# Attention front reordered and expert dispatch rebuilt in a one-core transformer layer with sixteen experts

## The edit

Front: the product of Wv and Wo is made before the projections; its turn and `Pv` follow between them; six projections stand ahead of the first scores, and the other six are spread over the first two tiles. Four of the last projections use banks 5 and 4. The residual rows are computed in tiles 1, 2 and 3 of attention, from a table `rest` that already has the bias in it, so GpSimd's three additions to `hrow` are gone. Dispatch: the repeated rows are those of the first tile of a sequence, the short store goes first; the bias of the logits is added by TensorE; the order in a group of four takes three VectorE operations in place of eight; ScalarE makes 25 of the 40 one-hot rows (the first 20 and the last 5) and VectorE 15; three expert loads and the load of `pick` go behind the stores of the shares.

```diff
-ROW_BATCH, ACT_ROWS = 5, 15
+ROW_BATCH, ACT_ROWS, DVE_ROWS = 5, 20, 15
-FREE_SOON = 8
-QK_BANKS = (1, 2, 0, 6, 7, 3, 5, 6, 7, 5, 7, 5)
-FIRST_QK, EARLY_QK = 8, 6
+QK_BANKS = (1, 2, 0, 6, 7, 3, 5, 4, 5, 4, 5, 4)
+EARLY_QK = 6
-HROW_BANKS = (3, 4, 5)
+HROW_BANK = 7
+HROW_AT = {1: 0, 2: 1, 3: 2}
...
 # SyncE: stores and loads
+                sp.dma_start(table[first:first + SHORT, cols], source[0:SHORT, b * TB, :]).then_inc(s[arrived], 16)
+                sp.dma_start(table[first + SHORT:first + CB, cols].rearrange("(t p) n -> p t n", p=RT),
+                             source[:, b * TB + 1:(b + 1) * TB, :]).then_inc(s[arrived], 16)
...
             sp.wait_ge(s["vw_saved"], 3)
+            sp.wait_ge(s["hrow_saved"], 3)
             load_experts(0, FREE_EARLY)
             store_rows(0)
             sp.wait_ge(s["pv_done"], NT)
             store_rows(1)
-            load_experts(FREE_EARLY, FREE_SOON)
             store_shares(0)
             store_shares(1)
-            sp.dma_start(pick, d["pick"]).then_inc(s["pick_in"], 16)
             sp.wait_ge(s["logit_done"], len(TURNS))
             sp.wait_ge(s["tab_in"], 16 * 10)
             sp.wait_ge(s["h2_in"], 16 * (2 * B + 1))
             sp.wait_ge(xg_in[1], 16)
-            load_experts(FREE_SOON, E)
+            load_experts(FREE_EARLY, E)
+            sp.dma_start(pick, d["pick"]).then_inc(s["pick_in"], 16)
...
 # GpSimd
+            pool.tensor_copy(rest[:, :], table[:, :]).then_inc(s["rest_set"], 1)
+            pool.tensor_tensor(rest[0:BF, :], table[0:BF, :], bo[0:BF, :], ALU.add).then_inc(s["rest_set"], 1)
...
-                pool.tensor_tensor(hb[:, ts, :], hrow[:, ts, :], bo2[:, :].unsqueeze(1).to_broadcast([RT, n, D]), ALU.add)\
-                    .then_inc(s["hb_ready"], 1)
...
 # ScalarE
-            act.activation(std1[:, 0:1], eps[:, :], ACT.Silu)
+            far_rows(0, 0)
+            route_exponentials(1)
+            near_rows(0, 0)
+            for n in range(1, ACT_ROWS // ROW_BATCH):
+                far_rows(n, n * ROW_BATCH)
+                near_rows(n, n * ROW_BATCH)
+            last_rows = ACT_ROWS + DVE_ROWS
+            far_rows(ACT_ROWS // ROW_BATCH, last_rows)
+            near_rows(ACT_ROWS // ROW_BATCH, last_rows)
+            act.activation(std1[:, 0:1], eps[:, :], ACT.Silu)
...
 # TensorE
-            residual_rows(0)
+            pe.wait_ge(s["wv_in"], 32)
+            wv_times_wo(0, VC // 2)
             pe.wait_ge(s["away_ready"], 1)
             pe.transpose(ps[:, 0, 0:112], away[:, :], eye[0:112, 0:112]).then_inc(s["away_done"], 1)
-            residual_rows(1)
+            pe.wait_ge(s["wv2_in"], 32)
+            wv_times_wo(VC // 2, VC // 2 + 3)
...
+            wv_times_wo(VC // 2 + 3, VC).then_inc(s["wvo_done"], 1)
...
+            for i in range(3):
+                project(i)
+            turn_wvo()
+            for i in range(3, EARLY_QK):
+                project(i)
+            pe.wait_ge(s["wvo_saved"], 2)
+            mm(ps[0:112, WVO_BANK, 0:D], awayT[:, :], wvo[:, :], start=True, stop=True).then_inc(s["pv_made"], 1)
+            project(6)
             pe.wait_ge(s["qklo_done"], EARLY_QK)
             scores(0)
-            turn_wvo()
+            project(7)
+            values(0)
+            values(1)
+            scores(1)
             project(8)
             project(9)
-            scores(1)
...
             for t in range(NT):
                 if t >= 2:
                     times_values(t - 2)
                 if t + 2 < NT:
                     scores(t + 2)
+                if t == 0:
+                    project(10)
+                    project(11)
+                    pe.wait_ge(s["qklo_done"], len(PROJECTIONS))
...
+                if t in HROW_AT:
+                    residual_rows(HROW_AT[t])
...
 # VectorE: order in a group (route_order)
-                for w, off in wins:
-                    last = dve.tensor_tensor(w[:, gs, off:4], lg[:, gs, 0:4 - off], lg[:, gs, off:4], ALU.is_ge)
-                link(last)
-                for (w, off), o in zip(wins, (rank, part2, part3)):
-                    last = dve.tensor_tensor(o[:, gs, :], w[:, gs, 0:4], w[:, gs, off:off + 4], ALU.subtract)
-                link(last)
-                link(dve.tensor_tensor(rank[:, gs, :], rank[:, gs, :], part2[:, gs, :], ALU.add))
-                link(dve.tensor_tensor(rank[:, gs, :], rank[:, gs, :], part3[:, gs, :], ALU.add))
+                link(dve.tensor_tensor(ahead[:, :, :, 0:4], sliding(padded[:, gs, :], 0, 1),
+                                       lg[:, gs, :].unsqueeze(2).to_broadcast([RT, n, 3, 4]), ALU.is_ge))
+                link(dve.tensor_tensor(margin[:, :, :, :], ahead[:, :, :, 0:4],
+                                       sliding(ahead.rearrange("p g k e -> p g (k e)"), 3, 7), ALU.subtract))
+                link(dve.tensor_reduce(rank[:, gs, :], margin.rearrange("p g k e -> p g e k"), X, ALU.add))
...
 # VectorE: one-hot rows, one call behind spread_code(1) in place of one before find_places(1) and one behind spread_code(1)
-            def spread_rows(b, first):
+            def spread_rows():
...
-                for i in range(first, K * TB, ROW_BATCH):
+                for i in range(ACT_ROWS, ACT_ROWS + DVE_ROWS, ROW_BATCH):
```

More of the change, by code:

```diff
@@ L126, in row_start @@
 def row_start(t):
-    return t // TB * CB + min(t % TB * RT, CB - RT)
+    return t // TB * CB + max(t % TB * RT - TWICE, 0)
 def key_span(j):
@@ L183, in dispatch_constants @@
     tile = np.arange(NT * (1 + G)) // (1 + G)
-    again = (tile % TB == TB - 1)[None, :] & (p < TWICE)[:, None]
+    again = (tile % TB == 0)[None, :] & (p >= SHORT)[:, None]
     k[:, KD_VALID:KD_VALID + NT * (1 + G)] = np.where(again, 0.0, 1.0)
@@ L243, in build, with sliding @@
         NG = NT * (1 + G)
[L244 to L249, removed]
+        pr, rank, top2, rn, margin, padded, ahead = carve(region_b[:, 2 * 6 * RT:], *[(RT, NG * 4)] * 4, (RT, NG // B * 12),
+                                                          (RT, NG * 7), (RT, NG // B * 24))
+        padded = padded.rearrange("p (g e) -> p g e", e=7)
+        lg = padded[:, :, 3:7]
+        pr, rank, top2, rn = (r.rearrange("p (g e) -> p g e", e=4) for r in (pr, rank, top2, rn))
+        ahead = ahead.rearrange("p (g k e) -> p g k e", k=3, e=8)
+        margin = margin.rearrange("p (g k e) -> p g k e", k=3, e=4)
+        def sliding(row, at, step):
+            return bass.AP(row.tensor, row.offset + at, [list(row.ap[0]), list(row.ap[1]), [step, 3], [1, 4]])
         slot_rows, slot_first = carve(region_a, (RT, NT * K * SL // 2), (RT, NT * K * E))
@@ L356, in build @@
         part = front("part", [112, 2])
+        rest = front("rest", [112, D])
         away = front("away", [112, D])
@@ L549, in _ @@
             pool.tensor_copy(before[:, :], kd[0:RT, KD_BEFORE:KD_BEFORE + SL]).then_inc(s["masks_set"], 1)
-            for w, off in wins:
[L552 to L561, removed]
-                pool.tensor_tensor(hb[:, ts, :], hrow[:, ts, :], bo2[:, :].unsqueeze(1).to_broadcast([RT, n, D]), ALU.add)\
-                    .then_inc(s["hb_ready"], 1)
+            pool.memset(padded[:, :, :], -3.0e38).then_inc(s["wins_set"], 1)
+            pool.memset(ahead[:, :, :, :], 1.0).then_inc(s["wins_set"], 1)
             def add_residual(t):
                 pool.wait_ge(s["attended_ready"], t + 1)
-                pool.wait_ge(s["hb_ready"], t // 4 + 1)
-                pool.tensor_tensor(h2row[:, t, :], attended[:, t % 2, :], hb[:, t, :], ALU.add).then_inc(s["h2_ready"], 1)
+                pool.wait_ge(s["hrow_saved"], t // 4 + 1)
+                pool.tensor_tensor(h2row[:, t, :], attended[:, t % 2, :], hrow[:, t, :], ALU.add).then_inc(s["h2_ready"], 1)
             def normalize(t):
@@ L691, in _ @@
             act.activation(awayT[:, :], ps[:, 0, 0:112], ACT.Copy).then_inc(s["away_saved"], 1)
+            act.wait_ge(s["lexp_done"], 2)
+            act.activation(lexp[:, :], ldot[:, :], ACT.Exp).then_inc(s["lexp_done"], 1)
             act.wait_ge(s["pqk_done"], 1)
@@ L704, in high_qk @@
                                bias=bqk[:, part:part + 1]).then_inc(s["qkhi_done"], 1)
[L706 to L711, removed]
             act.wait_ge(s["wvo_done"], 1)
             act.activation(wvoT[:, :], ps[:, WVO_BANK, 0:D + 1], ACT.Copy).then_inc(s["wvoT_saved"], 1)
[L714 to L717, removed]
+            for i in range(4):
+                high_qk(i)
+            act.wait_ge(s["wvo_turned"], 1)
+            act.activation(wvo[:, :], ps[:, WVO_BANK, 256:256 + D], ACT.Copy).then_inc(s["wvo_saved"], 1)
+            act.activation(bvo[:, :], ps[0:RT, WVO_BANK, 384:384 + D], ACT.Copy).then_inc(s["wvo_saved"], 1)
+            for i in range(4, EARLY_QK):
+                high_qk(i)
+            act.wait_ge(s["pv_made"], 1)
+            act.activation(Pv[:, :], ps[0:112, WVO_BANK, 0:D], ACT.Copy, scale=-1.0).then_inc(s["pv_kept"], 1)
             def save_values(g):
@@ L754, in route_exponentials @@
```

(122 more changed lines are left out.)

46 lines of the change are left out of this document (19 added, 27 removed).

## What the kernel has to compute

```python
h = tok_embedding(x)                       # 89 columns by id, 39 from a windowed spectrum by frame
n = layernorm(h)
Q1, Q2, K1, K2 = split(n @ Wqkv + bqkv, 4) # 64 columns each
a = softmax(Q1 @ K1.T * s) - lam * softmax(Q2 @ K2.T * s)
h = h + (a @ (n @ Wv + bv)) @ Wo + bo      # Wv is 128 x 2048, Wo is 2048 x 128
n = layernorm(h)
tw = routing_weights(n)                    # groups: top 2 of 4; in each group: top 2 of 4 experts; cut at 0.9
h = h + sum(tw[:, e] * ((silu(n @ W1[e]) * (n @ W3[e])) @ W2[e]) for e in range(16))
```

## Where the time went without the edit

| what | before |
|---|---|
| median of the runs | 264.09 us (263.63 to 264.78) |
| profiled execution | 263.54 us, its span 261.7 us |
| busy share of TensorE, VectorE, ScalarE, GpSimd | 88%, 58%, 51%, 49% |
| share of the chain that ended last: TensorE, SyncE's queue, VectorE | 73%, 8%, 7% |
| five one-hot rows on ScalarE (lines 796 and 800) | 1.55 + 0.83 us |
| TensorE's granted clock from 80 to 90 us, from 95 to 105 us, and behind that | 0.50, 0.50, 0.99 of full |
| TensorE busy in the 157 us from 105 us on | 152.22 us |

### One profiled run, no edit

The page is one execution under the profiler, slowest core; times in us unless marked ns, Lnnn a source line. Parts: engine busy times, 40 slices in busy tenths (PEclk is TensorE's granted clock), DMA queues, the critical chain, the costliest instruction groups (busy, mean ns, idle before and its releaser), DMA issues.

```text
span 261.7 us, 5660 instructions
## 1 busy us (share of the span) xinstructions
PE 229.6 (88%) x1890; PEld 215.9 (82%) x1890; DVE 151.4 (58%) x436; ACT 133.5 (51%) x267; POOL 128.4 (49%) x181
## 2 busy tenths in 40 slices
PE   7889877999645663999999999999999999999993
PEld 2665756999634652999999999999999999999993
DVE  5766369799699994275344324446545444454471
ACT  4725487598623900233223275666665666763033
POOL 3050004077664334767667667767667676542000
PEclk9999999799995575799999999999999999999999
DMA  6999300950211936899251211111211141100988
GB/s 181 337 333 301 84 0 1 362 242 15 56 26 49 331 67 163 317 404 385 58 150 54 56 43 55 55 46 54 56 44 55 54 140 46 45 33 21 258 259 227
DMA packets 19179, 35.74 MB, mean 137 GB/s; under 512 B 3742, under 2 KB 11855, under 8 KB 18928
## 3 DMA queue, kind: packets, MB, share of 16 engines
q1 hardware_dynamic: 16072, 28.81, 33.4%
q0 software_dynamic: 3008, 6.56, 8.2%
q10 hardware_dynamic: 72, 0.02, 0.0%
HBM read 26.71 MB, written 8.66 MB: 135 GB/s over the span
## 4 chain that ended last, share of the span: by engine, by line
PE 73%; SPq 8%; DVE 7%; ACT 4%; DMA 4%; issue 3%; POOL 1%; DVEq 0%; ACTq 0%; POOLq 0%
PE ps L1113 17%; PE ps L1119 17%; PE ps L1134 16%; SPq L463 6%; PE ps L997 4%; PE ps L1194 3%; PE ps L912 2%; PE ps L1099 2%; PE ps L1167 2%; DMA x2tab_dram<-tw 2%; PE ps L885 2%; DVE region_a L1312 2%; PE ps L918 1%; PE ps L1024 1%; PE ps L962 1%
## 5 line engine op out<-in xcount | busy, mean ns | idle before, releaser
L1553 DVE TENSOR_TENSOR hT<-sil,ps 128x512 f32<-128x512 f32 x48 | 33.0, 687 | 71.0 <-ACT sil L814 47.4
L638 POOL DMA_INDIRECT yk_dram<-yg,to x46 | 46.8, 1017 | 31.9 <-DVE yg L1568 29.8
L632 POOL DMA_INDIRECT xg<-x2tab_dram,idx x48 | 46.6, 971 | 20.8 <-issue 14.3
L1134 PE MATMUL ps<-wall,hT 128*128 (+1 forms) x384 | 51.1, 276 | 0.4 <-DVE hT L1553 0.4
L1134 PEld LDWEIGHTS ps<-wall,hT 128*128 128x128 f32 x384 | 46.7, 192 | 0.6 <-issue 0.6
L821 ACT ACTIVATE w_up<-wall 128x1024 f32 x32 | 33.8, 1057 | 12.7 <-issue 12.7
L807 ACT ACTIVATE xTb<-ps 128x128 f32<-128x128 f32 x48 | 13.3, 277 | 51.9 <-PE ps L1099 51.8
L814 ACT ACTIVATE sil<-ps 128x512 f32<-128x512 f32 x48 | 28.1, 584 | 11.4 <-PE ps L1113 11.4
L1113 PE MATMUL ps<-xTb,w_up 128*128 128x128 f32 x256 | 33.8, 275 | 0.0
L1119 PE MATMUL ps<-xTb,w_up 128*128 128x128 f32 x256 | 33.8, 275 | 0.0
L1119 PEld LDWEIGHTS ps<-xTb,w_up 128*128 128x128 f32 x256 | 31.2, 192 | 0.0
(11 more groups left out here) (247 smaller groups left out, 393.3 us busy)
## 6 DMA issues: line engine op xcount, KB each, us to landing
wall<-in_wexp_dram SPq DMA_DIRECT2D x16, 768.0 KB, 7.7
region_b<-yk_dram SPq DMA_DIRECT2D x6, 448.0 KB, 5.5
yk_dram<-blank SPq DMA_DIRECT2D x8, 280.0 KB
out_dram<-wall SPq DMA_DIRECT2D x8, 256.0 KB, 2.5
ids_wide<-in_ids_dram SPq DMA_DIRECT2D x1, 1792.0 KB, 11.9
wvx<-in_wvx_dram SPq DMA_DIRECT2D x2, 516.0 KB, 8.4
wo<-in_wo_dram SPq DMA_DIRECT2D x2, 512.0 KB, 7.4
region_b<-in_pick_dram SPq DMA_DIRECT2D x1, 896.0 KB, 5.4
```

What stands on the lines that cost most here:

```text
L632: pool.indirect_dma_start(xg[:, b % NG8, :], None, x2tab, bass.IndirectOffsetOnAxis(idx[:, b:b + 1], 0))\
L638: pool.indirect_dma_start(yk_dram, bass.IndirectOffsetOnAxis(to[:, b:b + 1], 0), yg[:, b % 4, :], None)\
L1134: last = mm(ps[:, 4 + b % 2, 0:D], hT[:, b % 2, c * SL:(c + 1) * SL], w[:, c * D:(c + 1) * D], start=c == 0, stop=c == HC - 1)
L1553: dve.tensor_tensor(hT[:, b % 2, :], sil[:, b % 2, :], ps[:, 2 + b % 2, :], ALU.mult).then_inc(s["gate_done"], 1)
```

## Expected

Bounds: the chain to the first gather (stores of shares behind expert loads, then the list) and the front before the first scores. 6.5 + 3.7 = 10.2 us off, nothing behind the gather taking it back: 253.8 us, between 249.8 and 257.8.

## Measured

Run time went down by 2.8%.

| what | before | after |
|---|---|---|
| median of the executions | 264.14 us (263.63 to 264.78) | 257.39 us (254.56 to 257.93) |
| ratio | | 0.9722, 95% interval 0.9648 to 0.9796 |
| profiled execution, its span | 263.54 us, 261.7 us | 257.51 us, 255.7 us |
| first gather starts (chain of waits) | 100.68 us | 94.61 us |

The median before is of four executions here; the fourth, 264.19 us, moves it from 264.09 to 264.14. Ratios are ratios of means, and they leave out the one execution that was over 1.5% above the fastest of its kernel (264.94 us, with the loads put back).

The account below looks back on a forecast made before the run.

Parts of the forecast that it names:

- the store of shares behind the loads: Before the first gather, SyncE's queue: store issues in 8.27 us behind three expert loads; moved back, last store lands near 93 us.
- The dispatch, put at 6.5 us: Stretch before the first gather: earlier store and earlier list start the gather 6 to 7 us earlier, called 6.5.
- the front's 3.7 us: Stretch before and in attention: 3.5 us from earlier scores plus 1.2 from GpSimd's additions, less about 1 for residual rows.
- The order of a group with its bias: VectorE's path to the list: eight ordering operations become three, an estimated 1.1 us with the bias addition for each half.
- the 4.66 us alone: Last store of shares: with its 4.66 us, from shares ready near 88 us, it lands near 93 us.
- the earlier scores: Product of Wv and Wo leaves the front; first scores start near 28 us instead of 32.15, counted as 3.5 us.
- GpSimd's additions that no longer run beside VectorE: GpSimd's additions beside a slow 1.32 us ratio on VectorE go, worth 1.2 us.
- residual rows in attention: Residual rows computed inside attention cost about 1 us of TensorE and ScalarE.
- The risk that was named: Eleven loads crowd the gathers, experts 4 and 5 arrive late; a 12 us stall gives 266 us; slower had 0.02.

## Looking back

### Why the prediction was right in direction and range, and its gain half as large again as the measured one

The measured time, 257.39 us against 264.14 us before (ratio 0.9722, interval 0.9648 to 0.9796), lies inside the range of 249.8 to 257.8 us and near its upper end; the forecast was 253.8 us (264.09 less 10.2 is 253.9), and 6.75 us came where 10.2 were forecast. That it lies inside is partly luck: the changed kernel has two levels of time, 257.9 and 255.2 us on average, the slower one is just outside the range, and nothing in the forecast told which level an execution takes.

**The main cause of the gain: the stores of the shares no longer wait behind three expert loads.** The forecast said that the store of shares behind the loads sets the first gather, and that moving the loads and `pick` (a load of 896 KB that VectorE needs later) back frees it. That step held. With only the three loads and `pick` moved (and VectorE's wait for `pick` at batch 20), the kernel before took 259.01 us beside 263.76, ratio 0.9827 (0.9801 to 0.9853), which is 4.5 us off in the mean; its gather started at 96.47 us in place of 100.68. With the whole change but the loads and `pick` put back it took 263.57 us beside 263.49, ratio 0.9964 (0.9909 to 1.0020). So without the move nothing can be measured in the median, and with it alone about 60% of the gain are there. Inside the changed kernel the move is worth more, 5.6 to 5.7 us at either level of the clock: 260.83 against 255.2 us at the high one (a single execution against the mean of five), 263.6 against 257.9 us at the low one.

**The dispatch, put at 6.5 us, gave 5.5.** From the start of the last tile's residual to the first gather it took 25.78 us before (74.90 to 100.68), and 20.28 and 20.30 us in two profiles of the changed kernel (74.33 to 94.61, 72.30 to 92.60). The forecast had the shares near 88 us, the last store landed near 93 us and the list ready near 93.3 us, all this before it took the front's 3.7 us off as well. The measured 88.03, 93.75 and 93.1 us look like hits, but they already have 0.57 us of the front's lead in them. Three things were mis-sized. The order of a group with its bias, put at 1.1 us less for each half, saved about 0.6 us of VectorE in the second half: the three operations run from 81.58 to 83.44 us, 1.86 us, against 2.2 us for the eight of before (83.00 to 85.20), and 0.3 us of bias addition went. The bias did not vanish either. It became one-row products on TensorE, and two groups of them stand in the chain with 0.50 us each, at half clock; the forecast had no term for that. And the short store, which now goes ahead of the long one, takes 0.94 us to issue between the shares and the 4.7 us to landing; the forecast counted the 4.66 us alone. The rest of the difference was not isolated by a run. Beyond the moved loads, list and front together are worth the step from a ratio of 0.9827 to 0.9725, about 1.0% or 2.7 us.

**The term that was wrong: 3.7 us from the front.** The forecast counted 3.5 us from the earlier scores, 1.2 us from GpSimd's additions that no longer run beside VectorE, less 1 us for residual rows in attention. Up to the product of tile 7 with the values this came true or more: the first scores started at 28.32 us (28 forecast, 32.15 before), the slow 1.32 us ratio took 0.22 us (1.1 us less, 1.2 forecast), and the product of tile 7 with the values started at 65.18 us against 69.24 us, 4.06 us earlier. Part of that was a gain the forecast did not name: the kernel before ran its first product with the values at the half clock, in 1.99 us, and the changed one in 1.09 us. The last tile's residual then started 0.57 us earlier only. The granted clock had fallen to 0.50 at about 65 us, where before it fell at about 77 us, and the three products in the chain took 2.13, 2.48 and 2.45 us in place of 1.18, 1.36 and 1.33: 3.2 us of the lead. The forecast assumed that TensorE runs attention's end at the clock it had before. The front alone, with the old ordering operations, one-hot rows and loads, took 264.52 us beside 263.49 us, ratio 1.0026 (0.9978 to 1.0074): no gain.

That the clock does this, and no wait of VectorE or GpSimd, is shown by the changed kernel itself: from the product of tile 7 to the last residual it took 9.15 us in the profile with the half clock and 5.96 us in the one with the full clock, and the three products (2.13, 2.48 and 2.45 us against 1.18, 1.36 and 1.31) account for all 3.2 us between them. Ten executions of it fall on two levels: five at a mean granted clock of 0.933 to 0.940 with 257.9 us on average, five at 0.960 to 0.964 with 255.2 us. In the profile of the second kind the gather started at 92.60 us, 2.0 us earlier than in the other. Nine small products of no use, put into TensorE's gaps (about 2 us in all), went with a clock of 0.955 or above in six of six executions, 255.20 to 257.09 us, and with a median of 255.87 us that was no better than the changed kernel's 255.66 beside it; thirty of them kept the clock at 0.954 or above in four of four, but took 259.81 us, since each group of six stood 1.34 us in the chain. The Trainium skill, "TensorE: Matmul & The Clock Gate", section "What's actually happening", says that the gate has two levels, 1.2 and 2.4 GHz, and goes by how busy the array has been; the rows agree in the two levels (0.50 and 1.00). The busy time of TensorE just ahead does not tell the two profiles apart: from 62 to 66 us it was 2.96 us where the clock fell at 65 us, and 2.84 us where it held until about 75 us.

**Where the missing 3.6 us are (257.39 against 253.8 us).** 2.2 us lie between the measured median and the faster level, 255.2 us on average, and 1.4 us between that level and the forecast. Even there the residual of the last tile leads by 2.6 us (72.30 against 74.90), not by 3.7, and the dispatch gives 5.5 us, not 6.5. The product of tile 7 started at 66.34 us in that profile, 1.2 us later than in the other. The two differ from the first 20 us on, as the 32 products of Wv and Wo show (shortest, median, longest ns, first and last start). The slower kind of execution:

```profile
L905 PE MATMUL ps<-wvx,wo x32: 272/276/554, 14.3 to 20.3; 128*128 128x129 f32 x32
```

and the faster kind:

```profile
L905 PE MATMUL ps<-wvx,wo x32: 272/422/555, 14.3 to 21.5; 128*128 128x129 f32 x32
```

More of these products took twice as long in the second, so the projections began 1.2 us later there. The same pairing holds in two further profiles: with the front alone these products started last at 20.4 us and the clock fell at 65 us, with the loads put back they started last at 21.6 us and it fell at about 75 us. So in these four profiles the execution that lost the clock late had lost more at the start. Whether the later start is what keeps the clock was not tested, and why it falls where it does in one execution and not in the next stays open.

**The risk that was named** (eleven loads behind the gather make experts 4 and 5 late) did not come: TensorE has no idle time in front of the expert products in the page after, and the time from gather to end is the same, 161.0 us before (261.7 less 100.68) and 161.1 us after (255.7 less 94.61); in the profile at the high clock it is 161.7 us (254.3 less 92.60), 0.6 us more. The real risk of the move lay elsewhere and was not seen: `pick` now lands behind the eleven loads. With VectorE's wait for it left ahead of the first batch, the moved loads took 283.25 us in place of 259.01, a stall of 25 us. The changed kernel carries the wait to batch 20, and so never meets it.

### What to carry to other kernels

Read first what releases the step that everything behind it needs. Here it was a small store in a queue behind three 768 KB loads, and until it was out of the way neither a front that led by 4 us nor a shorter list moved the median. When a load is moved to the back of a queue, look up every wait for it, and for all that is queued behind it. A lead won early has to be followed through the last stage in front of the bound: TensorE's granted clock can fall there and take the lead back, so look at the clock of several executions before you count it.

### What the hardware showed that was not expected

- One program has two levels of time 2.7 us apart (about 1%), told apart by the mean granted clock. On one chip, six executions of it: four from 254.81 to 256.09 us, two at 258.31 and 258.51. The kernel before stayed within a mean clock of 0.935 to 0.948.
- Products of the same shape took 272 or 555 ns between 14 and 21.5 us, though the granted clock of these stretches reads 1.00 in both profiles. Durations have to be read beside that column.
- The short store of shares (6.5 KB) issued in 0.72 and 0.94 us in two profiles of the changed kernel, when nothing had been issued on its queue for 2.8 us or more, in 5.17 and 5.18 us right behind stores of rows, and in 5.96 to 8.27 us with three expert loads ahead on the queue. The long one (26.5 KB) took 0.24 to 0.40 us each time. The last store landed 4.7 us after its issue began, with the loads ahead or without.
